# Nine looked-up tables instead of eight, transposed rows taken by ScalarE, one pair store per lane, another order at the end

**Trace summary.** How to read it: one execution, slowest core, us unless ns; L and a number is a source line. 1 busy time by engine, 2 the same in 40 slices (tenths; PEclk the granted TensorE clock), 3 DMA queues, 4 the chain that set the end, 5 groups by cost and what they waited for, 6 DMA issues and landing times.

```text
span 404.0 us, 10331 instructions
## 1 busy us (share of the span) xinstructions
PE 339.6 (84%) x4032; PEld 303.7 (75%) x4032; DVE 261.1 (65%) x448; ACT 98.7 (24%) x217; POOL 279.9 (69%) x298
## 2 busy tenths in 40 slices
PE   1167596998997989988999989888997989978977
PEld 0156586987886878977988877877886977967955
DVE  6873899899239861699329961898249861793010
ACT  1221222213321133212331143113321133113323
POOL 5777777777777777777777777777777777776000
PEclk9996698999999989999999999999999989999999
DMA  3457422441135211541126212531135112531130
GB/s 111 155 190 208 156 93 67 116 108 49 51 96 153 56 52 53 129 112 52 52 71 150 72 52 65 135 93 52 52 88 153 52 52 66 134 100 52 36 89 4
DMA packets 43960, 36.63 MB, mean 91 GB/s; under 512 B 33797, under 2 KB 37829, under 8 KB 43938
## 3 DMA queue, kind: packets, MB, share of 16 engines
q0 software_dynamic: 9216, 18.89, 16.3%
q1 hardware_dynamic: 34722, 17.43, 16.3%
HBM read 29.15 MB, written 7.14 MB: 90 GB/s over the span
## 4 chain that ended last, share of the span: by engine, by line
POOL 32%; PE 23%; issue 18%; DMA 14%; SPq 6%; DVE 5%; POOLq 1%; ACT 1%; DVEq 0%
POOL x L313 32%; DMA x_t<-tbl 8%; PE ps_g L558 8%; PE ps_g L498 6%; DMA x<-tbl,index_now 5%; SPq L268 4%; PE ps_t L482 3%; DVE marks L379 3%; PE ps_g L590 3%; PE ps_g L516 2%; SPq L239 1%; DMA scratch<-prod_store 1%; DMA mlp_store<-scratch 1%; SPq L244 1%; DVE x_t L422 1%
## 5 line engine op out<-in xcount | busy, mean ns | idle before, releaser
L313 POOL DMA_INDIRECT x<-tbl,index_now x288 | 278.8, 968 | 91.1 <-issue 84.4
L379 DVE TENSOR_SCALAR marks<-ps_w,row_number 125x512 fp32r<-125x512 f32 x272 | 184.6, 744 | 29.9 <-PE ps_g L516 29.0
L516 PE MATMUL ps_g<-marks,hot_hi 125*128 125x256 f32 x544 | 137.2, 293 | 10.0 <-issue 5.7
L516 PE MATMUL ps_g<-marks,hot_lo 125*128 125x256 f32 x544 | 133.5, 286 | 0.0
L516 PEld LDWEIGHTS ps_g<-marks,hot_hi 125*128 125x128 f32 x544 | 106.6, 196 | 11.3 <-issue 6.1
L516 PEld LDWEIGHTS ps_g<-marks,hot_lo 125*128 125x128 f32 x544 | 106.3, 195 | 0.0
L422 DVE COPY x_t<-ps_t 128x512 f32<-128x512 f32 (+1 forms) x80 | 50.0, 632 | 78.2 <-PE ps_t L482 78.0
L482 PE MATMUL ps_t<-ident,x 128*128 128x128 f32 x288 | 49.4, 291 | 40.1 <-DMA x<-tbl,index_now 38.0
L482 PEld LDWEIGHTS ps_t<-ident,x 128*128 128x128 f32 x288 | 31.0, 143 | 53.9 <-issue 24.8
L498 PE MATMUL ps_g<-x_t 128*54 128x54 f32 x2048 | 64.3, 224 | 2.6 <-DVE x_t L422 2.2
L498 PEld LDWEIGHTS ps_g<-x_t 128*54 128x54 f32 x2048 | 60.2, 139 | 8.0 <-issue 4.6
(11 more groups left out here) (85 smaller groups left out, 198.6 us busy)
## 6 DMA issues: line engine op xcount, KB each, us to landing
scratch<-prod_store SPq DMA_DIRECT2D x32, 175.5 KB
x<-tbl,index_now POOLq DMA_INDIRECT x288, 2.5
prod_store<-tbl SPq DMA_DIRECT2D x6, 500.0 KB
mlp_store<-scratch SPq DMA_DIRECT2D x24, 117.0 KB
scratch<-prod_store SPq DMA_DIRECT2D x32, 42.2 KB
x_t<-tbl SPq DMA_DIRECT2D x2, 625.0 KB
dense_new<-dense SPq DMA_DIRECT2D x8, 128.0 KB
mlp_store<-w_pair SPq DMA_DIRECT2D x1, 702.0 KB
```

What stands on the lines that cost most here:

```text
L313: pool.indirect_dma_start(out=x[t][:, n, :], out_offset=None, in_=tables[n], in_offset=bass.IndirectOffsetOnAxis(ap=index_now[t][:, n:n + ...
L379: nc.vector.tensor_scalar(marks[:, at % RING, :], ps_w[u % WIDE_BANKS][0:HR, :], row_number[:, at:at + 1], None, ALU.is_equal).then_inc(ma ...
L516: last = nc.tensor.matmul(bank[:, k * BATCH:(k + 1) * BATCH], part[:, at:at + D], marks[:, (marked(0, u) + c) % RING, k * BATCH:(k + 1) * ...
```

**Old kernel.**

| what | before |
|---|---|
| time, median of 3 runs (range) | 408.3 us (408.25 to 408.98) |
| time of the profiled execution | 405.83 us |
| span of the profiled execution | 404.0 us |
| TensorE busy | 339.6 us (84%), granted clock 0.966 of full speed |
| GpSimd busy | 279.9 us (69%) |
| VectorE busy | 261.1 us (65%) |
| ScalarE busy | 98.7 us (24%) |
| transfers | 43960 packets, 36.63 MB, mean 91 GB/s |

**Reference program.**

```python
e = jnp.stack([tbl_0[ids[:, 0]], ..., tbl_25[ids[:, 25]]], axis=1)
combined = jnp.concatenate([dense[:, None, :], e], axis=1)            # 2048 x 27 x 128
pairs = jnp.einsum('bnd,bmd->bnm', combined, combined)[:, _TRIU_I, _TRIU_J]
h = jnp.concatenate([dense, pairs, dense], axis=1)                     # 2048 x 607
h = jnp.maximum(h @ W_top1 + b_top1, 0.0)                              # 512
h = jnp.maximum(h @ W_top2 + b_top2, 0.0)                              # 256
y = h @ W_top3                                                         # 1
```

**Change tried.** A ninth table is kept on the chip and looked up by TensorE, so that 17 are gathered; the lookups are now five units (four of two tables, one of one), with a ring of 11 marks in place of 12. Each of the nine tables is loaded by two transfers, of 112 and of 13 rows, and the weights are loaded once all tables are split into their two parts. The copies of the transposed rows move from VectorE to ScalarE. The products of a lane go to the scratch by one store of 32 rows in place of two (27 rows, and the rows of the wrap-around again), and are loaded back by four transfers in place of three, with another order of the pairs. In the last batch the stores are issued by two queues, and the first layer of the batch before it is placed among the last transposes. The tables of the first batch are looked up in another order.

```diff
...
     HR = 125
+    HR_EVEN = HR // 16 * 16
     HC = [table.shape[0] // HR for table in hot_tables]
...
     UC = [HC[unit[0]] for unit in UNITS]
-    RING = 12
+    RING = 11
     PER_BATCH = sum(UC)
...
                     [[], [], [0, 1], [2, 3], []]]
-    LOOKUPS_AFTER = [[[], [], [0], [1], []],
-                     [[2], [3], [], [], []]]
+    LOOKUPS_AFTER = [[[], [0], [1], [2], []],
+                     [[3], [4], [], [], []]]
     LAYER1_AFTER, LAYER23_AFTER = 3, 4
     SPLIT_PAIRS_AFTER = (1, 2)
+    LAST_SPLIT_PAIRS_AFTER = (0, 4)
+    LAST_LAYER1_AFTER = [[0], [], [1], [2], [3]]
     TAKE_DENSE_AFTER, SPLIT_DENSE_AFTER = 2, 4
-    MARKS_AFTER = [[[(1, 4, 8)], [], [(2, 0, 4)], [(2, 4, 8)], [(3, 0, 4)]],
-                   [[(3, 4, 10)], [(0, 0, 4)], [(0, 4, 8)], [(1, 0, 4)], []]]
...
+    MARKS_AFTER = [[[(1, 0, 8)], [(2, 0, 4)], [(2, 4, 8)], [(3, 0, 4)], [(3, 4, 10)]],
+                   [[(4, 0, 10)], [(0, 0, 4)], [(0, 4, 8)], [], []]]
+    FIRST_LOOKUPS_AFTER = [[[1], [], [2], [], [3, 4]], [[], [], [], [], []]]
+    FIRST_TAKEN_AFTER = [[[], [], [], [], [0, 1, 2, 3, 4]], [[], [], [], [], []]]
+    FIRST_ROUNDS_AFTER = [[[], [], [], [], []], [[], [0, 1], [2, 3], [], []]]
+    WIDE_BANK = [0, 1, 0, 1, 0]
+    WIDE_ORDER = [2, 1, 3, 4, 5]
+    WIDE_AFTER = [(0, 2), (0, 3), (0, 4), (1, 1), (1, 0)]
...
         return (0, at - RING) if at >= RING else (1, at + (PER_BATCH - 1 - at) // RING * RING)
-    def lane_at(s):
-        return s % HALVES * AT_HALF + s // HALVES, s // HALVES
+    def products_of(s):
+        first, col = s % HALVES * AT_HALF + s // HALVES, s // HALVES
+        return slice(first, first + AT_HALF - col, HL), slice(col, HCOLS, HL)
     def made_wide(i, u):
-        return i * LOOKUPS + u + 1
+        return i * LOOKUPS + WIDE_ORDER[u]
     out_v = out.rearrange("b o -> o b")
...
         y_out = sem("y_out")
+        def store_products(engine, lanes):
+            for s in lanes:
+                rows, cols = products_of(s)
+                engine.dma_start(scratch[:, :, s, :], prod[rows, cols, :, :].rearrange("n m t g -> n m (t g)")
+                                 ).then_inc(scratch_out, 16)
...
         block = ctx.enter_context(nc.Block())
...
                 sp.dma_start(dense_new[:, :], dense[:, bass.ds(i * BATCH, BATCH)]).then_inc(dense_in, 16)
+            def load_pairs(i):
+                sp.wait_ge(scratch_out, (i + 1) * LANES * 16)
+                for k in range(KP):
+                    rows = min(PAIR_N, N - 1 - k * PAIR_N)
+                    at = k * PAIR_N * (N + 1) + 1
+                    near = flat[at:at + rows * (N + 1), :].rearrange("(n d) r -> d n r", d=N + 1)[0:HALF, :, :]
+                    sp.dma_start(pairs[0:rows * HALF, k, :], near).then_inc(pairs_in[k], 16)
+                at = HALF + 1
+                far = flat[at:at + HALF * (N + 1), :].rearrange("(n d) r -> d n r", d=N + 1)[0, :, :]
+                sp.dma_start(pairs[PAIR_K - HALF:PAIR_K, KP - 1, :], far).then_inc(pairs_in[KP - 1], 16)
             def turn_pairs(i, first=False):
...
                     sp.wait_ge(pairs_lo_ready, i * KP)
-                for s in range(LANES):
-                    row, col = lane_at(s)
-                    own = prod[row:row + HCOLS - col:HL, HL + col:HCOLS:HL, :, :].rearrange("n m t g -> n m (t g)")
-                    sp.dma_start(scratch[0:N, 1:N, s, :], own).then_inc(scratch_out, 16)
-                for s in range(LANES):
-                    row, col = lane_at(s)
-                    round_rows = prod[row + (HALF + 1) * HL:row + HCOLS - col:HL, col:HALF * HL:HL, :, :]
-                    sp.dma_start(scratch[HALF + 1:N, N:NW, s, :], round_rows.rearrange("n m t g -> n m (t g)")
-                                 ).then_inc(scratch_round_out, 16)
+                store_products(sp, range(LANES))
                 if first:
                     sp.wait_ge(w_split, 4)
...
+                load_pairs(i)
             def store_y(i):
...
             for h in range(HOT):
-                sp.dma_start(hot_raw[h], hot_tables[h].rearrange("(p c) d -> p (c d)", c=HC[h])
-                             ).then_inc(hot_in[h], 16)
-            sp.wait_ge(index_step, 6)
-            sp.wait_ge(hot_step, 3)
+                if h == IN_MLP[0]:
+                    sp.wait_ge(index_step, 6)
+                    sp.wait_ge(hot_step, 3)
+                sp.dma_start(hot_raw[h][0:HR_EVEN, :], by_row(h)[0:HR_EVEN, :]).then_inc(hot_in[h], 16)
+                sp.dma_start(hot_raw[h][HR_EVEN:HR, :], by_row(h)[HR_EVEN:HR, :]).then_inc(hot_in[h], 16)
+            sp.wait_ge(hot_lo_ready, HOT)
             sp.dma_start(w_dense2, w_dense.rearrange("(a p) h -> p a h", a=2)).then_inc(weights_in, 16)
...
             batch_turn(BATCHES - 1, last=True)
-            turn_pairs(BATCHES - 1)
+            sp.wait_ge(pairs_lo_ready, (BATCHES - 1) * KP)
+            sp.wait_ge(prod_ready, BATCHES * SLOTS * ROUNDS)
+            store_products(sp, range(LANES // 2))
+            load_pairs(BATCHES - 1)
             store_y(BATCHES - 2)
...
                                             ALU.subtract).then_inc(pairs_lo_ready, 1)
...
             def take_batch(i, first=False, last=False):
...
                     for q in range(CHUNKS):
-                        take_chunk(i, t, q, first)
...
                         for u, c0, c1 in MARKS_AFTER[t][q]:
-                            if t == 1 and u < WIDE_BANKS:
+                            if t == 1 and u < 2:
                                 if not last:
...
                                 make_marks(i, u, c0, c1)
-                        if t == 0 and q == (FIRST_DENSE_AFTER if first else TAKE_DENSE_AFTER):
+                        if (t, q) == (0, TAKE_DENSE_AFTER) and not first:
                             take_dense(i, first)
-                        if not first and (t, q) == SPLIT_PAIRS_AFTER:
+                        if not first and (t, q) == (LAST_SPLIT_PAIRS_AFTER if last else SPLIT_PAIRS_AFTER):
                             split_pairs(i - 1)
...
                     if not last:
+                        dve.wait_ge(transposed, chunk(i, t, CHUNKS))
                         hand_index(i + 1, t)
-            make_marks(0, 0, 0, 8, first=True)
-            make_marks(0, 1, 0, 4, first=True)
+            make_marks(0, 0, 0, 4, first=True)
+            for u in range(LOOKUPS):
+                split_tables(u)
+                if u == LOOKUPS - 1:
+                    take_dense(0, True)
+                make_marks(0, u, 4 if u == 0 else 0, UC[u], first=True)
             take_batch(0, first=True)
...
                             lookup(i, u, first)
-                            if u + WIDE_BANKS < LOOKUPS:
-                                make_wide(i, u + WIDE_BANKS)
-                            elif not last:
-                                make_wide(i + 1, u + WIDE_BANKS - LOOKUPS)
+                            later, of = WIDE_AFTER[u]
+                            if not (last and later):
+                                make_wide(i + later, of)
                     if mlp and t == SLOTS - 1:
...
                             layer3(i - 1)
+                    if last and t == SLOTS - 1:
+                        layer1(i - 1, False, tail=True, chunks=LAST_LAYER1_AFTER[q])
             pe.wait_ge(ident_half_ready, 1)
             pe.wait_ge(hot_index_ready, 1)
-            for u in range(WIDE_BANKS):
-                make_wide(0, u)
+            make_wide(0, 1)
+            make_wide(0, 0)
+            lookup(0, 0, True)
+            make_wide(0, 2)
             slot(0, 0, products=False, mlp=False)
...
             slot(BATCHES - 1, 1, mlp=False, last=True)
-            layer1(BATCHES - 2, False, tail=True, chunks=range(0, 1))
             slot(BATCHES, 0, transposes=False)
-            layer1(BATCHES - 2, False, tail=True, chunks=range(1, C1))
             layer2(BATCHES - 2, tail=True)
...
                     act.wait_ge(scratch_out, i * LANES * 16)
-                    act.wait_ge(scratch_round_out, i * LANES * 16)
-                nc.scalar.copy(prod[0:PROD_ROWS, :, t, r * RG:(r + 1) * RG],
-                               ps_g[r % ROUND_BANKS][0:PROD_ROWS, 0:RG * HCOLS].rearrange("p (k c) -> p c k", k=RG)
+                nc.scalar.copy(prod[:, :, t, r * RG:(r + 1) * RG],
+                               ps_g[r % ROUND_BANKS][:, 0:RG * HCOLS].rearrange("p (k c) -> p c k", k=RG)
                                ).then_inc(prod_ready, 1)
+            def take_chunk(i, t, q, first):
+                act.wait_ge(transposed, chunk(i, t, q) + 1)
+                bank = ps_t[(t * CHUNKS + q) % 2]
+                fs = gathered_in(q)
+                if q == 0 and not first:
+                    act.wait_ge(rounds_done, (tiles(i, t) - 1) * ROUNDS)
+                nc.scalar.copy(
+                    x_t[t][:, :].rearrange("p (g n s) -> p n g s", n=N, s=LANES)[:, 1 + fs.start:1 + fs.stop, :, :],
```

(93 more changed lines are left out.)

**Outcome.** Run time went down by 1.5%.

The change made the kernel faster: a median of 400.28 us (398.98 to 402.17, four runs) against 408.27 us of the kernel before (404.49 to 408.98, four runs), 8.0 us less. The ratio on record is 0.985 with a 95% interval of 0.981 to 0.989, nearer to 1 than the 0.980 of these two medians; by that interval the gain is some 4.5 to 8 us. The profiled execution of after took 399.75 us with a span of 397.9 us; that of before, with its span of 404.0 us, was one of its quicker ones (405.83 us).

What follows compares the result with a forecast made beforehand. GpSimd's stream of 288 gathers was taken to bound the kernel. Batches (5 to 6 us), start (2 to 3) and end (about 4) together gave -12 us of the 404.0 us span: 396 us, 386 to 407 in 8 cases of 10.

Steps and rivals of the forecast that it cites:

- The shorter stream of gathers: GpSimd's gathers: a ninth looked-up table removes 16 of 288 calls, about 20 us, and TensorE becomes the binding engine.
- the move of the copies to ScalarE: VectorE drops 50.0 us of copies to ScalarE, which has room; marks should run ahead and TensorE's idle time shrink.
- the two-piece loads: Table loads at the start: pieces of 112 rows spread better over DMA engines, so the ninth table comes no later.
- The gain in each batch: Each batch: 44.2 us in place of 45, with TensorE about 44; over seven batches about 5 to 6 us less.
- I give that about 4 us: End of the kernel: four stores on two queues replace eight on one ahead of the last landing, about 4 us less.
- The start: First batch: it ends with its gathers, some 2 to 3 us earlier, as the ninth table doesn't come later.
- The strongest way to the other side: TensorE keeps 3 us idle and pays lookups in full, 47 us a batch; ends give back half; about 412 us.
- The sum: Whole kernel: the terms together take 12 us off the span of 404.0 us, so about 396 us in the timing.

**Why the prediction was right, and where it was too large.**

The forecast was 396 us, 12 us less than before; the medians gave 400.3 us, 8.0 us less, and the two traces differ by 6.1 us. It was right in its direction and its main mechanism, near in one term partly by luck, and quite wrong in another.

**The shorter stream of gathers is the main cause, as forecast.** The prediction said that GpSimd's stream of 288 gathers bound the kernel and that 16 fewer would hand the bound to TensorE. With eight tables looked up again, and every other part of the change kept, the kernel took 407.9 us, the time of before within 0.7%, and TensorE's waits for gathers went from 10.9 back to 37.6 us. Together the other parts are worth nothing while 288 calls, 1.25 us apart, are issued one after another.

**Other parts are what lets the ninth table pay.** The prediction counted the move of the copies to ScalarE as room for VectorE, and the two-piece loads as a way for nine tables to come no later than eight. In the order in which the engines' lists now stand both proved to be needed: with the copies back on VectorE from the second batch on the kernel took 418.2 us, and with each table loaded in one piece 415.6 us, either slower than before the change. The price of a late table is also a matter of order: ScalarE now casts the tables ahead of its first copies, and with one piece TensorE waited 17.9 us for one of those copies. The new stores and loads of the products, the new order of the first batch's lookups and the later load of the weights were not undone alone; what they are worth is read off the traces only.

**The gain in each batch came out near its size, partly by luck.** The forecast was 44.2 us a batch in place of 45, about 44 us of them TensorE's work, and 5 to 6 us over seven batches; the traces show 44.6 in place of 45.6, 4.9 us over five. But TensorE's work is smaller. With VectorE's split of the pairs (of the products into a high and a low part) placed four marks earlier, TensorE was busy for 44.96 of 45 us and a batch took 41.9 us. By the forecast's own prices, 20 lookup products more at 0.117 us and 2 transposes less at 0.17 us, this is an estimate of 39.9 us of work before, and not the 41.9 busy us from which the forecast started. What fills the changed kernel's batch up to 44.6 us was not in the forecast at all. TensorE's waits for gathers did fall, by 27 us in all, but a new wait came in, for the split of the pairs, which stands in VectorE's list behind eight marks of the next batch: 10.5 us in five batches, 2.1 us each. After that wait the first layer ran at a granted clock of 0.77 in two of the five batches, 7.5 us in place of 6.0. The kernel with the earlier split took 388.6 us: that one place in the order cost 11.7 us, more than the change had gained.

**The step that failed is the end: "I give that about 4 us".** From the first layer of the sixth batch to the end of the span nothing was gained. Quicker stores and loads by themselves come near the term: with the first layer of the batch before last put back in its old place, the second layer of the last batch starts 15.07 us after the last products in place of 18.04 before the change, 3.0 us less. But the term counted the transfers alone. The change also places three quarters of that first layer, 4.3 us at 1.44 us each, ahead of the last products, where TensorE had no gap to fill any more, and takes them from the wait for the transfers, where they had been free. TensorE then stood still for 3.8 us, and its last layers ran at a mean granted clock of 0.71, a mixture of its two levels of 2.4 and 1.2 GHz, where before the change it was 1.00: a median of 415 ns a matmul in place of 283. With the old place put back the kernel took 394.1 us: 4.1 us came from the path and 2.5 from the clock. The Trainium skill, "TensorE: Matmul & The Clock Gate", Part 1, says that the throttled clock is the default state and that activity releases it; the two runs agree, as the same layer ran at 1.00 where its wait was filled with work.

**The start was sized somewhat high.** The forecast was 2 to 3 us, the first layer of the first batch came 1.4 us earlier. Up to 47 us the chain of work that ended last runs through VectorE's splits and marks, and then through GpSimd's calls to the gathers that land at 95.7 us; what took the rest was not followed further.

The strongest way to the other side, a TensorE that keeps its 3 us of idle time in each batch and pays the lookups in full, 47 us a batch, was close to what the kernel did with the copies left on VectorE: 48.0 us a batch. The sum also took the span to be 4 us short of the timing; the execution that was profiled was a quick one, and its own time is 1.8 us above its span.

**What to carry to other kernels.**

When work is moved off the engine that binds, ask of the engine that takes it over two things, its total and each place in its ordered list where it waits: here the total was smaller than forecast, and two places in the order, one small wait in each batch and one layer ahead of the last products, cost more than the whole change gained (11.7 and 6.2 us against 8.0). A free gap lies where an engine waits for something. Work that fills a wait at the end should stay there: here it was free, and TensorE's clock was 1.00 with it and 0.71 without. And parts that look like helpers of a change may be its conditions, so undo each one alone before crediting one.

**What the runs showed of the hardware.**

Here a load of 125 rows was slower than the same bytes as 112 and 13 rows. Tables of 500 KB were cast 4.3 to 4.8 us apart in one piece and 1.8 to 2.4 us apart, but for one gap of 3.1, in two; from 8 to 30 us the DMA engines were busy 0.46 of the time with one piece and 0.94 with two (163 and 243 GB/s). SyncE's issue of such a load took up to 4.9 us in place of two issues of 0.3 to 0.6 us. The Trainium skill, "DMA: Bandwidth & Descriptors", in the section on why a DMA increments its semaphore by 16, says that a transfer uses the largest number of engines up to 16 that divides the slowest dimension of both its sides. By that rule, with the rows as that dimension, an estimate is 5 engines for 125 rows, 16 for 112 and 13 for 13. No run here counts the engines of a transfer; the busy shares agree in direction.

The copy of 128x512 values from PSUM took 0.59 us on ScalarE and 0.68 us on VectorE, so the move cost no time in the copy itself.
